# Score stacks in two row tiles: 64 rows for each head, all stacks resident

## What was changed

Every head gets 64 rows of its own: heads 0 and 1 of a unit lie in partitions 0 to 63, heads 2 and 3 in 64 to 127. Products of scores contract over 48 to 54 rows of one half, and those of the two halves are issued one after the other into different banks. The masks are cut into halves likewise. All stacks of an attention stay resident and nothing is cleared; V comes padded from the host's weights, in one product of 512 columns for each tile of tokens. The maxima are split in three on GpSimd ahead of the turn, and ScalarE copies the turned rows. The causal sets come in a new order, with a short one last, and a step covers one key tile of two heads, where it covered two key tiles of one.

```diff
-    2: [("q", C), ("k", C), ("v", C), ("out", C), ...
-    3: [("q0", C), ("q1", C), ("k0", C), ("k1", C), ("v", 2 * C), ...
+    2: [("q", C), ("k", C), ("v", HEADS * STRIP), ("out", C), ...
+    3: [("q0", C), ("q1", C), ("k0", C), ("k1", C), ("v", HEADS * STRIP), ...
...
+        self.piece_rows = ROWS + 3 if causal else ROWS
+        self.score_rows = self.piece_rows + 3
-        self.sets = [(unit, qc) for qc in range(nq // self.qwidth) for unit in range(units)]
+        last = units - 1
+        self.sets = ([(u, 0) for u in range(last)] + [(u, 1) for u in range(units)] + [(last, 0)] if causal
+                     else [(u, 0) for u in range(units)])
...
-                for sl in range(SLOTS):
+                for pair in range(2):
                     keys = P * (qt + 1) if causal else SEQ
                     for pc in range(-(-keys // CH)):
-                        self.pieces.append((i, unit, sl, qt, pc, min(CH, keys - pc * CH)))
+                        for hf in range(2):
+                            self.pieces.append((i, unit, 2 * hf + pair, qt, pc, min(CH, keys - pc * CH)))
-        self.lead = 7 if causal else 5
+        self.lead = 8 if causal else 7
+    def step(self, k):
+        g, h, pair = k // SLOTS, k % SLOTS // 2, k % 2
+        i, unit, qc, kt, f = self.sequence[g]
+        diag = self.causal and kt >= TPC * qc
+        return i, unit, qc, kt + h * self.kpb, diag, f + (P * h if diag else 0), pair
...
-        qs = sb("qs", [P, 2, SLOTS, SEQ], BF16)
-        ks = sb("ks", [P, KBUFS, SLOTS, SEQ], BF16)
+        qs = sb("qs", [P, A2.units * 2 * SEQ], BF16)
+        ks = sb("ks", [P, A3.units, 2, SEQ], BF16)
...
# SyncE: loads of the stacks; the three rows of the maxima
+                for stack, src, tokens in ((q_stack(a)[:, unit, c], qd, slice(c * a.qwidth, (c + 1) * a.qwidth)),
+                                           (ks[:, unit, :, tokens], kd, tokens)):
+                    for hf in range(2):
+                        at = SLOTS * g + 2 * hf
+                        sp.dma_start(stack[half(hf, ROWS)],
+                                     src[m].rearrange("j (d h) t -> (j d) h t", h=HEADS)[:, at:at + 2, tokens]
+                                     ).then_inc(s(f"{n}_ld{c}_{unit}"), 16)
...
-                sp.wait_ge(s("att_msplit"), a.after("msplit") + i + 1)
-                for p in range(3):
-                    r = MAX_ROWS + 3 * half_of(unit) + p
-                    sp.dma_start(q_stack(a, unit)[r:r + 1, qc].rearrange("r n (q t) -> r (n q) t", t=P),
-                                 mpart[0:a.mrows, i % 2, p, :]).then_inc(s(f"{n}_mld{i % 2}"), 16)
-                if not a.causal and 1 <= unit <= a.units - KBUFS:
-                    load_keys(unit - 1 + KBUFS)
+                sp.wait_ge(s("att_mcopy"), a.after("mcopy") + i + 1)
+                rows = 3 * a.mrows // 2
+                for hf in range(2):
+                    sp.dma_start(q_stack(a)[half(hf, 3, a.piece_rows), unit, qc].rearrange("r n t -> r (n t)"),
+                                 mpart[hf * rows:(hf + 1) * rows, i % 2, :]
+                                 ).then_inc(s(f"{n}_mld{i % 2}"), 16)
...
# TensorE
+            def masked(out, kind, y, hf):
+                return pe.matmul(out, mask16[half(hf, HALF), kind, y, :], ident16[half(hf, HALF), HALF * hf:HALF * (hf + 1)],
+                                 start=False, stop=(y == 1))
...
-                rows = slice(0, MAX_ROWS if half_of(unit) else HALF)
-                last = pe.matmul(ps[:, bank, 0:keys], q_stack(a, unit)[rows, ...
-                                 k_stack(unit)[rows, sl, pc * CH:pc * CH + keys], start=True, stop=not diag)
+                rows = half(hf, a.piece_rows)
+                last = pe.matmul(ps[:, bank, 0:keys], q_stack(a)[rows, unit, ...
+                                 ks[rows, unit, sl % 2, pc * CH:pc * CH + keys], start=True, stop=not diag)
                 if diag:
-                    last = pe.matmul(ps[:, bank, keys - P:keys], ident16[:], mask16[:, P:2 * P],
-                                     start=False, stop=True)
+                    for y in range(2):
+                        last = masked(ps[:, bank, keys - P + HALF * y:keys - HALF + HALF * y], 1, y, hf)
...
-                pe.transpose(ps[0:a.mrows, a.row_bank["max", i], 0:P], negm[:, 0:a.mrows], ident[:]).then_inc(s("att_mturn"), 1)
+                pe.matmul(ps[0:3 * a.mrows, a.row_bank["max", i], 0:P], mthree[:, i % 2, 0:3 * a.mrows], ident16[:],
+                          start=True, stop=True).then_inc(s("att_mturn"), 1)
...
+            def scores(k):
+                i, unit, qc, t0, diag, g0, pair = a.step(k)
...
                 for j in range(a.kpb):
-                    t = kt + h * a.kpb + j
-                    last = pe.matmul(ps[:, bank, j * a.qwidth + g0:(j + 1) * a.qwidth], keys[:, t * P:(t + 1) * P],
-                                     queries[:, g0:a.qwidth], start=True, stop=not diag)
+                    for hf in range(2):
+                        rows = half(hf, a.score_rows)
+                        last = pe.matmul(ps[:, 2 * (k % 2) + hf, j * a.qwidth + g0:(j + 1) * a.qwidth],
+                                         ks[rows, unit, pair, (t0 + j) * P:(t0 + j + 1) * P],
+                                         q_stack(a)[rows, unit, qc, pair, g0:a.qwidth],
+                                         start=True, stop=not diag)
...
# ScalarE
+            def copy_max(i):
+                act.wait_ge(s("att_mturn"), a.after("mturn") + i + 1)
+                if i >= 2:
+                    act.wait_ge(s(f"{n}_mld{i % 2}"), 32 * (i // 2))
+                act.activation(mpart[0:3 * a.mrows, i % 2, :], ps[0:3 * a.mrows, a.row_bank["max", i], 0:P], ACT.Copy
+                               ).then_inc(s("att_mcopy"), 1)
...
# VectorE
-            def split_max(i):
...
-                link(dve.tensor_copy(part[:, 0, :], src))
-                link(dve.tensor_tensor(left, src, part[:, 0, :], ALU.subtract))
-                link(dve.tensor_copy(part[:, 1, :], left))
-                dve.tensor_tensor(part[:, 2, :], left, part[:, 1, :], ALU.subtract).then_inc(s("att_msplit"), 1)
...
# GpSimd
-            def zero_v(a):
-            def clear_stacks(what):
...
+            def split_maxima(a):
+                for i in range(len(a.sets)):
+                    pool.wait_ge(s("att_neg"), a.after("neg") + i + 1)
...
+                    chain(pool.tensor_copy(part[0], src))
+                    chain(pool.tensor_tensor(left, src, part[0], ALU.subtract))
+                    chain(pool.tensor_copy(part[1], left))
+                    pool.tensor_tensor(part[2], left, part[1], ALU.subtract).then_inc(s("att_msplit"), 1)
...
# the host
+    def strips(m):
+        out = np.zeros((HEADS, STRIP, C), np.float32)
+        for x, part in enumerate(m.reshape(-1, HEADS, HD, C)):
+            out[:, x * HD:(x + 1) * HD] = part
+        return out.reshape(-1, C)
```

More of the change, by code:

```diff
@@ L35 @@
 HEADS, HD = 16, 8
+SLOTS = 4
+STRIP = P // SLOTS
 EPS = 1e-5
@@ L158, in plan_rows @@
                 items += [("piece", m) for m in range(self.pieces_by(k - 1), self.pieces_by(k))]
-            g, sl = divmod(k, SLOTS)
-            if sl == self.out_slot and g - 2 in self.ends:
-                items.append(("out", self.ends.index(g - 2)))
+            if k - 3 in [self.sums_at(e) for e in self.ends]:
+                items.append(("out", [self.sums_at(e) for e in self.ends].index(k - 3)))
             beside.append(items)
@@ L199, in adaln_stack @@
         ident16 = sb("ident16", [P, P], BF16)
[L200 removed]
+        mask16 = sb("mask16", [P, 2, 2, P], BF16)
         ones = sb("ones", [P, P])
@@ L261, in adaln_stack, with q_stack, half @@
         block_own = own_place("block")
[L262 to L273, removed]
+        def q_stack(a):
+            return qs[:, 0:a.units * 2 * a.nq].rearrange("p (u c n t) -> p u c n t", u=a.units, n=2, t=a.qwidth)
+        def half(hf, rows, first=0):
+            return slice(HALF * hf + first, HALF * hf + first + rows)
         b1_row = rowc[:, 0:H1]
@@ L391, in loaded @@
         def loaded(a, i):
[L393 to L399, removed]
+            unit, qc = a.sets[i]
+            return [(f"{a.name}_ld{c}_{unit}", 64) for c in range(qc + 1)]
         def stores_done(engine, a, chunk=None):
@@ L620, in weighted @@
-            def weighted(g, eighth):
-                _, unit, qc, kt, f = a.sequence[g]
-                group = unit // a.maps
-                tiles = [(h, j) for h in range(2) for j in range(a.kpb)]
-                products = [(sl, *x) for x in tiles for sl in range(SLOTS)]
-                ended = len([e for e in a.ends if e < g])
-                fours = len(tiles)
-                for x in products[SLOTS * (fours * eighth // 8):SLOTS * (fours * (eighth + 1) // 8)]:
-                    sl, h, j = x
-                    row, k = STRIP * sl, SLOTS * g + sl
-                    if x == products[0]:
```

(25 more changed lines are left out.)

257 lines of the change are left out of this document (111 added, 146 removed).

## The program it belongs to

```python
# layer 2 attention: causal, with a position bias; x is (2, 1024, 128), 16 heads of width 8
q, k, v = (to_heads(q), to_heads(k), to_heads(v))
scores = jnp.einsum('bhqd,bhkd->bhqk', q, k) * scale
scores = scores + alibi_bias(H, L)[None]          # -inf where key > query
attn = jax.nn.softmax(scores, axis=-1)
ctx = jnp.einsum('bhqk,bhkd->bhqd', attn, v)
...
# layer 3 attention: not causal, two maps per head; v has 16 features per head
attn1 = jnp.einsum('bhid,bhjd->bhij', q1, k1) * scale
attn2 = jnp.einsum('bhid,bhjd->bhij', q2, k2) * scale
probs = jax.nn.softmax(attn1, axis=-1) - lam * jax.nn.softmax(attn2, axis=-1)
out = jnp.einsum('bhij,bhjd->bhid', probs, v)
```

## The kernel as it stood

| | |
|---|---|
| median of 3 runs | 726.4 us |
| the profiled execution, its own time | 726.3 us |
| its span, slowest core | 724.2 us |
| TensorE busy | 541.2 us (75%) |
| VectorE busy | 445.4 us (62%) |
| ScalarE busy | 259.8 us (36%) |
| GpSimd busy | 60.5 us (8%) |
| causal attention, first piece to last exponential | about 219 to 395 us |
| second attention | about 584 to 705 us |

### Profiler output for the unedited kernel

One profiled execution on the slowest core, in us unless ns is written; L12 is line 12 of the kernel. 1 busy time (PEld: TensorE's weight loads), 2 busy tenths in 40 slices (PEclk: granted clock), 3 DMA queues, 4 the chain that ended last, 5 costly groups with the idle time before them and its releaser, 6 DMA issues.

```text
span 724.2 us, 7534 instructions; the slowest of 8 cores (706.7 to 724.2 us)
## 1 busy us (share of the span) xinstructions
PE 541.2 (75%) x2789; PEld 252.3 (35%) x2804; DVE 445.4 (62%) x1011; ACT 259.8 (36%) x346; POOL 60.5 (8%) x43
## 2 busy tenths in 40 slices
PE   2563667757755499999998392999943879999985
PEld 1241424354321144434333261444421213434443
DVE  5899564553455388878840641455588458988812
ACT  2240232210030045566677120122223215766772
POOL 4221101110110000000000400000024000000000
PEclk9965578768775589999999777899985657999996
DMA  8100003205039400000000106400005901111000
GB/s 250 41 0 1 0 0 102 88 3 118 0 108 182 59 3 2 2 0 3 2 2 16 43 10 130 96 0 0 1 20 186 163 1 23 23 23 23 2 1 7
DMA packets 30375, 31.38 MB, mean 43 GB/s; under 512 B 3166, under 2 KB 28006, under 8 KB 29670
## 3 DMA queue, kind: packets, MB, share of 16 engines
q1 hardware_dynamic: 30340, 30.92, 17.9%
HBM read 23.49 MB, written 7.27 MB: 42 GB/s over the span
## 4 chain that ended last, share of the span: by engine, by line
PE 38%; issue 24%; DVE 19%; DMA 8%; SPq 5%; ACT 4%; POOL 1%; POOLq 0%; DVEq 0%; ACTq 0%
PE ps L581 5%; DVE xn L1289 5%; PE ps L638 4%; PE ps L880 4%; PE ps L889 4%; PE ps L891 3%; PE ps L613 3%; DMA work<-gates 3%; SPq L517 3%; DVE stats L1278 2%; DMA kd<-work 2%; ACT work L1034 2%; PE ps L584 1%; DMA qs<-mpart 1%; PE ps L763 1%
## 5 line engine op out<-in xcount | busy, mean ns | idle before, releaser
L1208 DVE TENSOR_REDUCE mcol<-ps 128x1 f32<-128x512 f32 (+3 forms) x320 | 183.7, 605 | 62.2 <-PE ps L584 31.2
L1034 ACT ACTIVATE work<-ps,lift 128x1024 f32<-128x1024 f32 (+1 forms) x160 | 161.6, 1029 | 148.6 <-PE ps L616 78.2
L581 PE MATMUL ps<-ks,qs 64*128 64x512 bf16 (+7 forms) x320 | 118.2, 394 | 11.5 <-DMA ks<-kd 7.5
L613 PE MATMUL ps<-qs,ks 128*128 128x256 bf16 (+3 forms) x433 | 89.4, 302 | 6.8 <-DMA qs<-mpart 4.2
L638 PE MATMUL ps<-work 128*32 128x256 f32 (+3 forms) x896 | 81.4, 438 | 1.3 <-ACT xn L1021 0.9
L1694 POOL TENSOR_TENSOR rstd<-var,mhalf 128x4 f32<-128x4 f32 (+1 forms) x21 | 21.7, 1033 | 608.4 <-DVE var L1284 424.7
L613 PEld LDWEIGHTS ps<-qs,ks 128*128 128x128 bf16 x448 | 41.1, 101 | 55.3 <-issue 30.6
L581 PEld LDWEIGHTS ps<-ks,qs 64*128 64x128 bf16 (+1 forms) x320 | 30.0, 99 | 86.6 <-DVE mcol L1208 44.1
L683 PE MATMUL ps<-ident,xn 128*128 128x128 f32 x72 | 19.0, 415 | 53.2 <-DVE xn L1289 53.0
L1153 ACT ACTIVATE work<-ps 128x512 f32<-128x512 f32 x32 | 18.9, 597 | 75.3 <-PE ps L889 75.3
L880 PE MATMUL ps<-work,w 128*128 128x512 f32 x64 | 34.1, 616 | 15.3 <-DVE work L1571 15.3
(11 more groups left out here) (263 smaller groups left out, 660.7 us busy)
## 6 DMA issues: line engine op xcount, KB each, us to landing
work<-gates SPq DMA_DIRECT2D x8, 512.0 KB, 11.5
w<-in_w SPq DMA_DIRECT2D x1, 3072.0 KB, 13.3
ks<-kd SPq DMA_DIRECT2D x8, 384.0 KB, 4.8
kd<-work SPq DMA_DIRECT2D x6, 384.0 KB, 3.5
work<-gates SPq DMA_DIRECT2D x8, 256.0 KB, 9.3
kd<-work SPq DMA_DIRECT2D x6, 256.0 KB, 3.6
qs<-qd SPq DMA_DIRECT2D x8, 192.0 KB, 6.1
ks<-kd SPq DMA_DIRECT2D x8, 192.0 KB, 6.9
```

The costliest lines, as they stand in the source:

```text
L581: last = pe.matmul(ps[:, bank, 0:keys], q_stack(a, unit)[rows, qt // a.otiles, sl, qt % a.otiles * P:(qt % a.otiles + 1) * P], k_stack(uni ...
L613: last = pe.matmul(ps[:, bank, j * a.qwidth + g0:(j + 1) * a.qwidth], keys[:, t * P:(t + 1) * P], queries[:, g0:a.qwidth], start=True, sto ...
L1034: act.activation(pslots[:, k % PSLOTS, :, f:CH], ps[:, bank:bank + 2, f:CH], ACT.Exp, bias=lift[:]).then_inc(s(n + "_exp"), 1)
L1208: dve.tensor_reduce(mcol[:, row, pc:pc + 1], ps[:, a.row_bank["piece", m], 0:keys], AX.X, ALU.max).then_inc(s(n + "_mx"), 1)
```

## Measured

The kernel now needs 7.4% less time.

| | before | after |
|---|---|---|
| median | 728.8 us (4 runs, 726.4 to 732.5) | 680.3 us (4 runs, 671.6 to 682.6) |
| ratio to before | | 0.9256, 95% interval 0.9142 to 0.9371 |
| profiled execution | 726.3 us | 682.6 us |
| its span, slowest core | 724.2 us | 680.4 us |

A forecast was written before the change was run, and what follows sets the result against it. Both attention stages were taken as bound by TensorE, with VectorE close behind. From 726.4 us, causal stage -28, second attention -6 and stalls +4 gave 696 us, 8 in 10 between 675 and 716.

The forecast's parts named there:

- Causal attention, steps: Causal attention's score and maxima steps: 12 us of VectorE's waits and 7 us of its splits saved.
- VectorE's waits: Causal attention: paired products and masks cost half, taking back 12 of VectorE's 18.1 us idle waiting for TensorE.
- its splits: Causal attention: splitting the maxima moves from VectorE to GpSimd, four operations of about 0.28 us per set, 7 us saved.
- VectorE was to become the limit: Attention: with pairs running together at half cost, VectorE replaces TensorE as the limit.
- Causal tail: End of causal attention, about 26 us: a half-length last set loses half of its exponentials, 12 us saved.
- The way to the other side: TensorE, less busy, gets half its clock and limits both stages: about 745 us; over 1% slower given 0.06.
- Second attention: Second attention: 5 us of idle and 8 us of splits saved, tail +2 us, queued loads about +5 us; net -6 us.
- Its steps to the last maxima product: Second attention's maxima: 5 us of VectorE's idle time and 8 us of its splits saved.
- the tail: Second attention's end: two more steps of lead add 2 us.
- loads queued ahead of the first maxima: Second attention: loads of all keys now queue ahead of the first maxima, costing about 5 us.
- 4 us of stalls in the new way of the maxima: Maxima's new path, GpSimd to TensorE to ScalarE to the DMA: 4 us of stalls added.
- The wider value products: Causal attention's sum: value products of 512 columns in place of 128 add 3 us.

## Afterwards

### Why the prediction was right in direction and wrong in size

The prediction was 696 us, 30 us less than before, between 675 and 716 us. The ratio gives 672 us, 54 us less and 3 us below the range; the median of the four runs, 680.3 us, is within it. It was right that the kernel becomes faster and wrong about what makes it so. Two steps failed, with opposite signs: GpSimd's memsets, which were put at nothing, took away 28 us, and the causal attention's steps, of which 19 us were to go, took 8.5 us longer, since the clock did not stay. That these two errors, 28.0 and 27.5 us, cancel is luck. What is left of the difference is smaller terms below: the waits for the first maxima, the second attention, the value products and the stalls.

- **A term that was not in the sum: GpSimd's memsets.** The change drops the clearing of the stacks and of the value area, 24 us of memsets on an engine that was 8% busy. The prediction gave it no price. It is the main cause of the measured outcome: with the memsets alone put back, and all else as after, the kernel took 702.6 us, ratio 0.9658 (0.9566 to 0.9749) for 0.9256 (0.9142 to 0.9371), 29 us of the 54 (0.040 of 727 us); by stretches of the trace it is 28 of 52 us. In the trace of before a VectorE normalisation beside each memset, or pair of them, lasts just as long as they do: 10.37, 3.51, 6.92 and 3.51 us where most of its neighbours take 0.34 us; without memsets none does. This is 22 us of VectorE's busy time; for the other 6 us of the 28 no cause is shown. Six memsets of 3.51 us, 21.1 us in all, set where VectorE reduces from PSUM, left its reductions at 554 ns (556 without). The Trainium skill's page "SBUF — State Buffer", section "SBUF: two separate sides", says that GpSimd shares a pair of SBUF ports with VectorE when that works in a two-port mode, and that whichever starts first holds the pair for its whole instruction; the durations of these normalisations agree. Which mode the normalisations run in no run here shows.
- **Causal attention, steps: -19 us was forecast (12 us of VectorE's waits, 7 us of its splits), and the stretch became 8.5 us longer.** This is the other step that failed. It took it that products side by side halve TensorE's time while its clock stays. The clock did not: within the steps it was 0.5 for 51 to 72 us, 10 to 13 us before. Over the 32 core records of the kernel after and of the three variants that leave these steps' products as they are (the memsets put back, extra products ahead of the steps, memsets during the steps) the steps' length rises by 0.34 us with each us at half clock, between 51 and 92 us of it. Drawn on to the 11.7 us of the kernel before, far outside of these records, the line gives an estimated 128 us, 17 us less than the 145.4 us measured. With score products, maxima products and masks in one tile shape, one at a time, and all else as after but for the right weights, which that kernel leaves out, the clock was 0.5 for 3.7 us of the steps and they took 139.6 us. So the new order of sets and the earlier start are not to blame, the narrow products and the small masks together are.
- **VectorE was to become the limit.** True in the second attention (its maxima busy 53.7 of 62 us), not in the causal one, where it is busy 14 to 15 us of 20 even at a granted 0.90 to 0.93 and waits 52.3 us in 134.
- **Causal tail: 12 us were forecast from a shorter last set, 10.3 us were measured** (24.7 to 14.4 us between last maxima product and last exponential).
- **The way to the other side was TensorE at half its clock in both stages, and 745 us.** It named the right mechanism, which came true for a part of one stage, 62 us of the causal steps, and cost an estimated 17 us there. The 745 us themselves were not worked out from any row.
- **Second attention: -6 us forecast, -15.8 us measured.** Its steps to the last maxima product went down by 11.0 us where 13 us were forecast, the tail by none where +2 us were. The 5 us for loads queued ahead of the first maxima did not come: from first maxima product to first exponential it is 19.3 us for 24.2. Of the 11 us about 6 are the side by side (102.1 us with products one at a time, 96.3 with pairs); that the rest is the split gone from VectorE is argued from its rows, not tested.
- **The first maxima's way back through the DMA** was not priced, and is 6.7 us shorter in the causal attention. On core 4 the transfer of the first maxima was issued at 226.9 us and the first score product started at 236.5 us before, 211.8 and 214.7 us after. The loads ahead of it are now half as large each and go to both halves of the partitions; that this is the reason is argued, not tested.
- **4 us of stalls in the new way of the maxima:** TensorE waited 5.8 us for GpSimd in the causal attention and 3.6 us in the second (core 4). How much of this lies in the stages' times is not shown.
- **The wider value products: +3 us forecast.** With the memsets alone put back, the stretch ahead of the causal attention's first maxima product, which holds these products, took 213.5 us for 212.6 before: 0.9 us more, in which the 3 us are not to be seen.

Taken together, two heads side by side are worth nothing here that these runs can measure: in one shape and one at a time, with everything else of the change but the right weights, the stages come out 5.8 us shorter in the causal attention and 5.8 us longer in the second, and the whole ratio is 0.9425 (0.9294 to 0.9557) against 0.9256 (0.9142 to 0.9371), intervals that overlap. By stages the median core gained 28.0 us in the three stretches that held memsets, 10.3 us in the causal tail, 11.6 us in the two waits for the first maxima (6.7 and 4.9) and 11.0 us in the second attention's middle, and lost 8.5 us in the causal middle, 52.3 us with the small rest: more than half of it lies where the change only takes something away.

### What to carry to other kernels

An idle engine is not a free one: before a memset or copy on GpSimd is called off the path, look in the timeline at what VectorE does in that very stretch, and whether one of its SBUF to SBUF instructions lasts as long. When products are made narrower or side by side, price the clock too: look at the granted clock of each window, count the changes of tile shape, and keep all that is interleaved (masks included) in one shape: each change costs about 0.1 us, whatever the clock does. A stage's sum should be checked end to end against the events of the trace, since a change takes effect also where it only removes something.

### What the runs showed of the hardware

- A change of tile shape behind a bfloat16 product left 90 to 117 ns (medians by kind of change, five kernels) in which nothing streamed, at full and at half clock. The page "TensorEngine Tiling (Array Packing)" of the Trainium skill, section "Key Properties", says that changing the tiling mode drains TensorE; the traces agree and give the price.
- TensorE was busy 205.00 of 205 us by the profile and was granted 0.50 throughout, with products of 96 and 48 to 54 rows in turn. With 96 rows only, it was busy 88.16 of 90 us and granted 0.93 (0.5 until 602.1 us, 1.00 from there). The page "TensorE: Matmul & The Clock Gate" of the Trainium skill, section "What's actually happening", lets the clock follow how busy TensorE has been. If that is read as the profile's busy time the runs differ from it, and the measurement decides: the busy time of the profile does not tell the clock.
- 32 whole products ahead of the steps raised the clock for 7 to 10 us, and it fell back once the steps ran.
- What remains open: how much of the half clock in the causal attention of the kernel after is due to the small masks and how much to the pairs, since whole masks between 64-row tiles made it worse (102.6 us at half clock) and both went away together in the run that held 1.00. Two things in the traces narrow it. The pairs alone do not do it: in the second attention, which has them and no masks, the half clock lasts 15.7 us of the steps for 13.1 before. Nor do changes of shape alone: the steps of the kernel after have 119 among 1293 products, those of the kernel before 212 among 1028 and are at half clock for 11.7 us only.
